# An LSTM with residual on eight cores: four of the input loads move to a second engine's DMA queue

## The edit

SyncE's queue keeps Wx, Wh and the first half of x, in the old order. The second half of x, bias, eye and h0 are issued by ScalarE, ahead of everything else in its program. Semaphores and waits stay as they were.

```diff
         def _(sp):
             sp.dma_start(wx_raw[:, 0], Wx[:, 0]).then_inc(s_wx[0], 16)
-            sp.dma_start(x_sb[:, places(1)], x[:, places(1)]).then_inc(s_x[1], 16)
             sp.dma_start(wx_raw[:, 1], Wx[:, 1]).then_inc(s_wx[1], 16)
-            sp.dma_start(bias_sb[:, :], bias).then_inc(s_bias, 16)
-            sp.dma_start(eye_sb[:, :], eye).then_inc(s_eye_in, 16)
             for k in range(BLOCKS):
                 for part in range(2):
                     sp.dma_start(wh_raw[:, k, gate_blocks(part)], Wh[:, k, gate_blocks(part)]).then_inc(s_wh[k][part], 16)
-            sp.dma_start(h0_sb[:, :], h0).then_inc(s_small, 16)
             sp.dma_start(x_sb[:, places(0)], x[:, places(0)]).then_inc(s_x[0], 16)
...
         @block.scalar
         def _(act):
+
+            act.dma_start(x_sb[:, places(1)], x[:, places(1)]).then_inc(s_x[1], 16)
+            act.dma_start(bias_sb[:, :], bias).then_inc(s_bias, 16)
+            act.dma_start(eye_sb[:, :], eye).then_inc(s_eye_in, 16)
+            act.dma_start(h0_sb[:, :], h0).then_inc(s_small, 16)
 
             act.wait_ge(s_ones, 1)
             nc.scalar.activation(table[:, :], ones[0:1, 0:1], ACT.Sigmoid)
```

## What the kernel has to compute

```python
xW = einsum('ntd,dg->ntg', x, Wx) + b
def step(carry, xw_t):
    prev_h, prev_c = carry
    a = xw_t + prev_h @ Wh
    i, f, o = sigmoid(a[:, :H]), sigmoid(a[:, H:2*H]), sigmoid(a[:, 2*H:3*H])
    g = tanh(a[:, 3*H:])
    next_c = f * prev_c + i * g
    next_h = o * tanh(next_c)
    return (next_h, next_c), next_h
_, hs = scan(step, (h0, zeros), swapaxes(xW, 0, 1))
return x + swapaxes(hs, 0, 1)
```

## The kernel as it stood

| what | value |
|---|---|
| time, median of 3 runs | 185.68 us (183.85 to 185.98) |
| the profiled execution: its own time / span of its slowest core | 185.71 us / 183.5 us |
| spans of cores 0 to 7 | 178.1, 181.5, 180.8, 182.5, 180.0, 182.7, 178.4, 183.5 us |
| mean granted TensorE clock of cores 0 to 7 | 0.964, 0.948, 0.936, 0.949, 0.946, 0.959, 0.954, 0.930 |
| issue to landing on core 7, median: Wx, x, Wh | 7.7, 8.4, 9.8 us |
| issue to landing on core 7: eye, bias | 8.9, 9.6 us |

### One profiled run, no edit

How to read it: one execution, slowest core, us unless ns; L and a number is a source line. 1 busy time by engine, 2 the same in 40 slices (tenths; PEclk the granted TensorE clock), 3 DMA queues, 4 the chain that set the end, 5 groups by cost and what they waited for, 6 DMA issues and landing times.

```text
span 183.5 us, 6618 instructions; the slowest of 8 cores (178.1 to 183.5 us)
## 1 busy us (share of the span) xinstructions
PE 157.2 (86%) x2574; PEld 130.1 (71%) x2574; DVE 122.5 (67%) x605; ACT 95.5 (52%) x428; POOL 43.6 (24%) x78
## 2 busy tenths in 40 slices
PE   6972984689999999999999999999999999999910
PEld 2350352457777777799889888988988898898810
DVE  1145678996588887778866676667667666766770
ACT  3064453345677776756465456545545644555430
POOL 1360759950000000010110111011032323223320
PEclk9999589555999999999999999999999999999995
DMA  4894000000000000000000000000000100101100
GB/s 79 242 210 170 0 4 2 2 0 4 0 4 0 0 5 0 4 5 0 4 5 0 4 4 4 2 4 5 4 0 5 59 4 4 63 4 57 32 29 14
DMA packets 2485, 4.74 MB, mean 26 GB/s; under 512 B 528, under 2 KB 1040, under 8 KB 2448
## 3 DMA queue, kind: packets, MB, share of 16 engines
q1 hardware_dynamic: 2448, 4.27, 8.6%
HBM read 3.22 MB, written 1.05 MB: 23 GB/s over the span
## 4 chain that ended last, share of the span: by engine, by line
PE 46%; DVE 33%; ACT 7%; DMA 5%; issue 3%; SPq 3%; DVEq 0%
PE psum L560 25%; PE psum L489 15%; DVE c L752 9%; DVE prod L746 9%; DVE prod L741 7%; ACT sig_if L449 6%; DMA wh_raw<-Wh 5%; DVE h_hi L719 3%; PE psum L552 3%; PE psum L482 2%; PE psum L513 1%; SPq L297 1%; ACT tanh_c L458 1%; SPq L298 1%; DVE xw_lo L654 1%
## 5 line engine op out<-in xcount | busy, mean ns | idle before, releaser
L560 PE MATMUL psum<-h_hi,wh_hi 128*128 128x64 f16 x880 | 57.9, 197 | 10.8 <-DVE h_hi L719 10.8
L449 ACT ACTIVATE sig_if<-psum 128x128 f32<-128x128 f32 x110 | 30.8, 281 | 46.3 <-PE psum L560 46.2
L560 PEld LDWEIGHTS psum<-h_hi,wh_hi 128*128 128x128 f16 x880 | 42.8, 100 | 16.7 <-DVE h_hi L719 16.6
L741 DVE TENSOR_TENSOR prod<-sig_if,c 128x64 f32<-128x64 f32 x110 | 26.3, 239 | 32.1 <-ACT sig_if L449 32.0
L560 PE MATMUL psum<-h_hi,wh_lo 128*128 128x64 f16 x576 | 46.3, 192 | 0.0
L372 POOL TENSOR_TENSOR h_f<-sig_o,tanh_c 128x64 f32<-128x64 f32 x37 | 13.2, 357 | 108.9 <-ACT tanh_c L458 108.9
L458 ACT ACTIVATE tanh_c<-c 128x64 f32<-128x64 f32 x110 | 26.2, 254 | 22.0 <-DVE c L752 13.5
L560 PE MATMUL psum<-h_lo,wh_hi 128*128 128x64 f16 x576 | 36.2, 194 | 0.0
L560 PEld LDWEIGHTS psum<-h_hi,wh_lo 128*128 128x128 f16 x576 | 31.5, 97 | 0.0
L552 PE MATMUL psum<-xw_hi,eye_scaled 128*128 128x192 f32 (+1 forms) x108 | 29.8, 310 | 0.0
L719 DVE SCALAR_TENSOR_TENSOR h_hi<-sig_o,tanh_c 128x64 f16<-128x64 f32 x108 | 23.0, 226 | 9.5 <-ACT tanh_c L458 9.5
(11 more groups left out here) (81 smaller groups left out, 169.4 us busy)
## 6 DMA issues: line engine op xcount, KB each, us to landing
wx_raw<-Wx SPq DMA_DIRECT2D x2, 512.0 KB, 7.7
x_sb<-x SPq DMA_DIRECT2D x2, 512.0 KB, 8.4
wh_raw<-Wh SPq DMA_DIRECT2D x4, 256.0 KB, 9.8
y<-y_sb SPq DMA_DIRECT2D x3, 256.0 KB, 3.0
y<-y_sb SPq DMA_DIRECT2D x1, 128.0 KB, 2.2
y<-y_sb SPq DMA_DIRECT2D x2, 64.0 KB, 1.6
eye_sb<-eye SPq DMA_DIRECT2D x1, 64.0 KB, 8.9
bias_sb<-bias SPq DMA_DIRECT2D x1, 4.0 KB, 9.6
```

The source lines that it names most:

```text
L449: nc.scalar.activation(sig_if[:, m].rearrange("p f c -> p (f c)"), gate_psum(m)[:, 0:2 * COLS], ACT.Sigmoid, scale=unscale).then_inc(s_sig ...
L560: done = nc.tensor.matmul(gate_psum(bank)[:, at * COLS:(at + 1) * COLS], weights[:, k, r], state[:, k, start:start + COLS], start=False, s ...
L741: nc.vector.tensor_tensor(prod[:, m, F], sig_if[:, m, F], c[:, m, state], ALU.mult).then_inc(s_prod[m], 1)
```

## Expected

The start was taken to be bound by the chain through SyncE's queue into the load of Wh, waited for until 15.75 us. Terms: 1.0 + 0.4 - 0.3 = 1.1 us, so 185.7 - 1.1 = 184.6 us, range 181.6 to 187.2 us.

## On the chip

Change in run time: +0.77%.

The changed kernel took 187.15 us (median of 20 runs, 185.16 to 189.32) against 185.14 us before. The ratio is 1.0077, with a 95% interval of 1.0047 to 1.0108: slower, by less than 2%. In a second comparison, made later, it was 1.0032 (0.9994 to 1.0070). So the two comparisons put the loss at 0.8% and 0.3%; its sign is settled by the first one, its size isn't. Ratios and means leave out executions that count as slow (in the first comparison five of the 20, all above 188 us), which is why the first ratio is smaller than that of the two medians.

What follows compares the result with a forecast made beforehand.

Steps and rivals of the forecast that it cites:

- The bytes ahead of Wh, and not its issue, set its landing: Start, load of Wh: issued some 3.4 us earlier, but DMA engines 0.94 busy from 10.4 to 14.4 us limit the gain.
- Wh lands 1.0 us earlier: Start, load of Wh: dry DMA time, mostly 14.4 to 18.3 us, and the small transfers' lag give 1.0 us.
- TensorE's clock may stay up, worth 0.4 us: Bridge of 8 matmuls: less idling before it keeps the clock up on some slow cores, up to 1.4 us, counted 0.4.
- x and the first block of Wx both land at about 9.1 us, off the path, and 0.3 us leak: Start, projection: sharing engines gives VectorE two casts in a row, projection perhaps 0.6 us later; 0.3 us loss counted.
- The way named for the other side: First loads: interleaved queues land Wx and Wh later, lowered clock lasts longer, 187.5 us; no chance of its own given.

## Looking back

### Why the prediction was wrong

The prediction was a gain of 1.1 us (184.6 us); the measured time was 187.15 us against 185.14 us, a loss of 0.8% in one comparison and 0.3% in a second.

The main cause, as far as the runs show it: Wh, which the first recurrent step waits for, was issued 3.5 us earlier and landed no earlier, because the DMA engines were already busy; with two queues the end of the loading was stretched, and Wh landed later. VectorE began to reduce the maxima of Wh at 17.32 us in the mean of the cores instead of 16.31 us (16.93 against 16.69 us in a second execution of each start), and the mean core span grew by 0.55 us. The longest span, which is the part of the time that lies in the cores, grew by about as much (183.70 and 183.60 us against 183.17 to 183.19 us). The rest of the loss, some 0.7 us of 1.4 in the first comparison and 0.2 of 0.6 in the second, lies outside the core spans, and its cause stays open.

What in the two queues stretches the loading is shown only in part. With the three small transfers (bias, eye, h0) alone on ScalarE's queue the mean core span was 181.61 us, as with the whole change (181.56 and 181.53 us), against 180.93 us before; with x alone on it, it was 181.10 us. But the longest span was that of the kernel before in both (183.29 and 183.10 us against 183.19 us), so neither half alone makes the slowest core later. And with all four transfers on ScalarE's queue but issued 0.7 us later, the mean span was 180.44 us against 180.98 us, so small transfers in a second queue aren't enough to lengthen it.

- The bytes ahead of Wh, and not its issue, set its landing: right, but not all of it. The DMA engines were 0.94 busy on core 7 in the kernel before, and Wh issued 3.5 us earlier landed no earlier. From 9 to 12 us a core moved 239 GB/s in the mean before and 240 GB/s after. The Trainium skill, DMA: Bandwidth & Descriptors, section Issuing engines are not separate DMA queues, says that transfers started by different engines run on the same 16 DMA engines and interleave, so that several issuing engines save only issue time. The trace agrees that they interleave: with x issued beside it by ScalarE, the first block of Wx was cast at 8.33 us instead of 6.33.
- Wh lands 1.0 us earlier: this step failed. It rested on the low DMA share, 0.42 from 14.4 to 18.3 us, read as dry time that an earlier issue could fill. That share was the tail of the loading, and no byte was waiting to be issued in it: on that core the last load was issued by 10.9 us. In its place the maxima were reduced 0.2 to 1.0 us later, and the mean span was 0.55 us longer over many executions. Time in this stage could be won in another way: with one queue as before and eye issued behind Wh, the longest span was 182.54 us against 183.19.
- What was left out: half of x, the last in SyncE's queue, is in flight while Wh lands, and being behind it in the queue doesn't keep it from taking its share. Held until Wh had landed, with all else as changed, the maxima were reduced at 15.42 us, 1.5 to 1.9 us earlier than in the changed kernel, and the mean span fell to 180.65 us. Whether its earlier issue is part of what the change lost isn't settled: issued at about its old time, it left the ratio at 1.006, but the mean span only 0.32 ±0.21 us above that of the kernel before.
- TensorE's clock may stay up, worth 0.4 us: it brought nothing that can be seen. On the slowest core the bridge of 8 matmuls took 1.90 us instead of 3.53, at the full clock, and the lowered clock came later, at 34 to 46 us; the time from the maxima to the end was 164.5 us against 164.6 in the mean of the cores.
- x and the first block of Wx both land at about 9.1 us, off the path, and 0.3 us leak: right in the moment on the slowest core (9.4 and 9.2 us), and the price is no larger than said: with x alone on ScalarE's queue the mean span was 0.17 us longer, with an error of 0.14, and the ratio was 1.0005.
- The way named for the other side, two queues whose transfers take turns so that Wx and Wh land later, with a lowered clock that lasts longer, at 187.5 us, comes nearest. Its first half is what was seen, except that no run shows the turns themselves; its second half isn't, as the time behind the maxima didn't grow. The measured 187.15 us is near its time partly by luck, since about half of the loss in that comparison lies outside the core spans. The error was in giving it little weight against a gain that no row showed.

What stays open. First, why the end of the loading is stretched. The small transfers in a second queue, the earlier issue of all that stands behind them in the first, and the order in which x and Wx land changed together, and the runs part them only for the mean span. On the slowest core bias, 4 KB behind x in its queue, landed at 13.7 us (1.16 + 12.5), 4 us after x. The Trainium skill, DMA: Bandwidth & Descriptors, section Queues, rings and completion order, says that each DMA engine alternates between the queues a packet at a time; no run here shows the turns. The second open thing is the time beyond the longest span, 2.83 us in the first comparison of the change, 2.32 us in the second, against 2.06 to 2.15 us before. It isn't the number of ScalarE's transfers alone, since eight late ones left it at 1.85 us, and the traces don't show it. It is most of the reason that the ratio itself varies from 1.003 to 1.008.

### What to carry to other kernels

An earlier issue doesn't speed up a transfer while the DMA engines are busy; what is kept out of flight before it lands does. Look at the DMA share and the GB/s of the stretch before the landing, over all cores, and if the engines are busy there, hold back what isn't needed yet with a wait on the landing (here 15.4 us instead of 16.9 to 17.3 us for the step that waited). The kernel's time need not follow: it was 1.0025 of the kernel before (0.9982 to 1.0068). Don't expect a second queue to help the small transfers or the large ones that the start hangs on; here it lengthened the mean span by 0.6 to 0.7 us or shortened it by 0.5 us, depending on 0.7 us in the moment of issue. And read a start over all cores and more than one execution: a mean span that falls (180.44 us) is worth nothing if one core is left behind (183.5 us), and one core's 155 GB/s was 240 in the mean of eight.

### What the runs showed of the hardware

- A queue kept the order of its transfers in issue, but a later one still took bandwidth from an earlier one: with half of x behind Wh in SyncE's queue the maxima began to be reduced between 16.1 and 19.3 us on the eight cores (15.2 and 18.0 us in a second execution), without it in flight between 15.1 and 15.9 us.
- The order of landing of two large transfers in two queues hung on 0.7 us: with x issued at 0.72 us it and the first block of Wx, issued at 0.73 us, were cast at 8.5 and 8.3 us in the mean; issued at 1.43 us, x came at 10.5 us and Wx at 6.4 us.
- Issuing isn't free for a computing engine: eight loads of 4 KB took ScalarE 3.7 us (0.38 + 3.34), nearly half a microsecond each.
